# Reordering the halo's share of the first expert layer, and holding one weighting in the second

### What is the reference?

```python
def ffn(x, gate_w, w1, w2, w3):                  # 8 experts, 128 -> 64 -> 128, two chosen per row
    scores = softmax(x @ gate_w)
    top_scores, top_idx = top_k(scores, 2)
    scale = zeros((T, E)).at[rows, top_idx].set(top_scores)
    xs = scale.T[:, :, None] * x[None, :, :]
    h = silu(einsum('etd,edh->eth', xs, w1)) * einsum('etd,edh->eth', xs, w3)
    return einsum('eth,ehd->etd', h, w2).sum(axis=0)

x = x + 0.5 * ffn(layernorm(x), ...)
x = x + attention(layernorm(x), 16 heads of 8, |i - j| <= 64)
x = x + 0.5 * ffn(layernorm(x), ...)
```

### What was edited?

In SyncE's queue the lower half of w1 goes ahead of the neighbours' x. On VectorE the halo's norm stands behind the weighting of the own w1 products, and its choice of experts behind the first own hidden product; TensorE and ScalarE take the halo's transpose and gate product behind the own up and up3 products, and TensorE takes the halo's up3 product behind the own down products. The halo's second weighting no longer runs on GpSimd as `uu`: VectorE weights the w3 product instead (`v`), and `h = v * (th + 1) * u`. In the second expert layer GpSimd's second half weighting waits for the scales of the second tile, and VectorE takes the second tile's upper up product earlier.

```diff
--- before.py
+++ after.py
@@ -390,8 +390,8 @@
 def sync_program(nc, sp, d, m, j, a, f2):
 
     sp.dma_start(m.x0[:, INNER:HALO], d.x[:, INNER:HALO]).then_inc(m.in_x, 16)
+    sp.dma_start(m.w1[:, LOWER], d.w13[:, LOWER]).then_inc(m.in_w1, 16)
     sp.dma_start(m.x0[:, HALO], d.x[:, HALO]).then_inc(m.in_x_rest, 16)
-    sp.dma_start(m.w1[:, LOWER], d.w13[:, LOWER]).then_inc(m.in_w1, 16)
     sp.dma_start(m.w3[:, LOWER], d.w13[:, EH:EH + EH // 2]).then_inc(m.in_w3, 16)
     sp.dma_start(m.w[:, 0:EH], d.w[:, 0:EH]).then_inc(m.in_w2, 16)
     sp.dma_start(m.bands[:], d.bands).then_inc(m.in_bands, 16)
@@ -439,14 +439,12 @@
     pool.wait_ge(n1.s_ve, OWN_TILES)
     nc.gpsimd.tensor_tensor(n1.rstd[:, INNER:HALO, 0], n1.ve[:, INNER:HALO, 0], m.mhalf[:], ALU.pow
                             ).then_inc(n1.s_rstd, OWN_TILES)
+    scaled_twice(f1, INNER)
     rstd(n1, HALO)
-    scaled_twice(f1, INNER)
-    marked(n1, f1, HALO)
     pool.wait_ge(f1.s_g, INNER + 1)
     scaled_twice(f1, OUTER)
+    marked(n1, f1, HALO)
     rstd(n2, INNER)
-    pool.wait_ge(n2.s_xn, INNER + 1)
-    scaled_twice(f1, HALO)
     rstd(n2, OUTER)
 
     pool.wait_ge(j.s_k, 3)
@@ -484,6 +482,7 @@
     weighted_half(f2, 0, 0)
     rstd(n3, 1)
     gate_weights(f2, 1)
+    pool.wait_ge(f2.s_sc, 2)
     weighted_half(f2, 0, 1)
     weighted_half(f2, 1, 0)
     weighted_half(f2, 1, 1)
@@ -574,6 +573,23 @@
         dve.wait_ge(f.s_uu, t + 1)
         nc.vector.scalar_tensor_tensor(f.g[:, t, :], f.th[:, t, :], 1.0, f.uu[:, t, :], ALU.add, ALU.mult
                                        ).then_inc(f.s_g, 1)
+
+    def scaled_up3(f, t):
+        dve.wait_ge(f.s_b, t + 1)
+        nc.vector.tensor_tensor(by_expert(f.v[:, t, :]), by_expert(f.b[t]),
+                                f.sc[:, t, :].unsqueeze(1).broadcast_to([P, FH, E]), ALU.mult).then_inc(f.s_v, 1)
+
+
+    def added_once(f, t):
+        dve.wait_ge(f.s_th, t + 1)
+        nc.vector.scalar_tensor_tensor(f.g[:, t, :], f.th[:, t, :], 1.0, f.u[:, t, :], ALU.add, ALU.mult
+                                       ).then_inc(f.s_g, 1)
+
+    def hidden_from_scaled(f, t):
+        dve.wait_ge(f.s_g, t + 1)
+        dve.wait_ge(f.s_v, 1)
+        for half in (LOWER, UPPER):
+            nc.vector.tensor_tensor(f.h[:, t, half], f.v[:, t, half], f.g[:, t, half], ALU.mult).then_inc(f.s_h, 1)
 
     def hidden_from(f, t):
         dve.wait_ge(f.s_g, t + 1)
@@ -621,41 +637,40 @@
     centred(n1, m.x0, INNER)
     centred(n1, m.x0, OUTER)
     own_variances(n1)
-    dve.wait_ge(m.in_x_rest, 16)
-    stats(n1, m.x0, HALO)
-    moments(n1, HALO)
-
     dve.wait_ge(m.in_small, 16)
     largest(f1, INNER)
     lowered(f1, INNER)
-    centred(n1, m.x0, HALO)
     largest(f1, OUTER)
     lowered(f1, OUTER)
     places(f1, INNER)
     places(f1, OUTER)
-    variance(n1, HALO)
     own_marked(n1, f1)
     own_quotients(f1)
     scales(f1, INNER, INNER)
     gated(f1, INNER)
     scales(f1, OUTER, INNER)
     gated(f1, OUTER)
+    dve.wait_ge(m.in_x_rest, 16)
+    stats(n1, m.x0, HALO)
+    moments(n1, HALO)
+    centred(n1, m.x0, HALO)
+    variance(n1, HALO)
+    added(f1, INNER)
+    hidden_from(f1, INNER)
     largest(f1, HALO)
     lowered(f1, HALO)
     places(f1, HALO)
     placed(f1, HALO)
-    added(f1, INNER)
-    hidden_from(f1, INNER)
-    quotient(f1, HALO)
-    scales(f1, HALO, HALO)
     added(f1, OUTER)
     hidden_from(f1, OUTER)
     second_stats(INNER)
+    quotient(f1, HALO)
+    scales(f1, HALO, HALO)
     gated(f1, HALO)
     normalised(n2, m.x1, INNER)
     second_stats(OUTER)
+    scaled_up3(f1, HALO)
     normalised(n2, m.x1, OUTER)
-    added(f1, HALO)
 
 
     dve.wait_ge(m.in_wa, 16)
@@ -755,7 +770,8 @@
         nc.vector.scalar_tensor_tensor(f.hT[:, t, 2 * i:2 * i + 2, :].rearrange("p n q -> p (n q)"), f.th[:, t, half],
                                        1.0, f.ww[:, t, half], ALU.add, ALU.mult).then_inc(f.s_h[t], 1)
 
-    hidden_from(f1, HALO)
+    added_once(f1, HALO)
+    hidden_from_scaled(f1, HALO)
     dve.wait_ge(m.in_bands, 16)
     for quad in range(QUADS):
         extremes(quad)
@@ -792,10 +808,10 @@
     gated_half(f2, 0, 1)
     gate_scales(f2, 1)
     up_product_half(f2, 1, 0)
+    up_product_half(f2, 1, 1)
     turned_half(f2, 0, 0)
+    gated_half(f2, 1, 0)
     turned_half(f2, 0, 1)
-    gated_half(f2, 1, 0)
-    up_product_half(f2, 1, 1)
     gated_half(f2, 1, 1)
     residual(f2, m.x2, m.x3, 0)
     turned_half(f2, 1, 0)
@@ -841,13 +857,13 @@
 
     transposed(n1, f1.xnT[:, INNER, :], INNER)
     transposed(n1, f1.xnT[:, OUTER, :], OUTER)
-    transposed(n1, f1.xnT[:, HALO, :], HALO)
     exponentials(n1, f1, INNER)
     exponentials(n1, f1, OUTER)
     tanh(f1, INNER)
     tanh(f1, OUTER)
+    transposed(n1, f1.xnT[:, HALO, :], HALO)
+    hidden_transposed(f1, INNER)
     exponentials(n1, f1, HALO)
-    hidden_transposed(f1, INNER)
     hidden_transposed(f1, OUTER)
     tanh(f1, HALO)
     transposed(n2, j.xnT[:, INNER, :], INNER)
@@ -998,23 +1014,23 @@
     padded_logits(n1, f1, INNER)
     padded_logits(n1, f1, OUTER)
     idle(IDLE_GATE, 0)
-    transpose(n1, HALO)
     idle(IDLE_LOAD, 0)
     pe.wait_ge(m.in_w1, 32)
     up(f1, INNER)
     up(f1, OUTER)
-    logits(n1, f1, HALO)
     pe.wait_ge(m.in_w3, 32)
     up3(f1, INNER)
     up3(f1, OUTER)
+    transpose(n1, HALO)
+    logits(n1, f1, HALO)
     up(f1, HALO)
     hidden_transposes(f1, INNER)
-    pe.wait_ge(f1.s_ex, TILES)
-    up3(f1, HALO)
     pe.wait_ge(m.in_w2, 16)
     down(f1, INNER)
     hidden_transposes(f1, OUTER)
     down(f1, OUTER)
+    pe.wait_ge(f1.s_ex, TILES)
+    up3(f1, HALO)
 
 
     def project_queries(t):
```

### What did one profiled run look like?

One profiled execution on the slowest core, in us unless ns is written; L12 is line 12 of the kernel. 1 busy time (PEld: TensorE's weight loads), 2 busy tenths in 40 slices (PEclk: granted clock), 3 DMA queues, 4 the chain that ended last, 5 costly groups with the idle time before them and its releaser, 6 DMA issues.

```text
span 56.8 us, 1722 instructions; the slowest of 8 cores (56.4 to 56.8 us)
## 1 busy us (share of the span) xinstructions
PE 49.0 (86%) x635; PEld 32.2 (57%) x636; DVE 41.1 (72%) x182; ACT 31.0 (55%) x90; POOL 16.4 (29%) x33
## 2 busy tenths in 40 slices
PE   4999759999989999997949999999999997949530
PEld 1335234436667467775626666586757795917510
DVE  1074946999995796599990948997877869799620
ACT  0074321715254698967699794998972451744100
POOL 5805121794039227005400000000003206538200
PEclk9999999999999999999999999999999999999999
DMA  0682895000000000000000000000000000000101
GB/s 0 143 99 45 260 320 134 0 0 0 6 0 0 0 0 12 0 6 0 12 0 0 0 0 12 0 0 0 0 12 0 12 0 6 0 0 0 46 0 46
DMA packets 1880, 1.66 MB, mean 29 GB/s; under 512 B 336, under 2 KB 1616, under 8 KB 1872
## 3 DMA queue, kind: packets, MB, share of 16 engines
q1 hardware_dynamic: 1152, 0.95, 7.4%
q10 hardware_dynamic: 720, 0.60, 4.0%
HBM read 1.42 MB, written 0.13 MB: 27 GB/s over the span
## 4 chain that ended last, share of the span: by engine, by line
PE 44%; DVE 23%; DMA 11%; POOL 7%; issue 7%; ACT 2%; SPq 1%; DVEq 0%; POOLq 0%
DMA w<-in_w 11%; PE psum L1079 10%; PE psum L1065 6%; PE psum L1103 4%; PE psum L1110 4%; POOL n_rstd L408 3%; PE psum L1030 3%; PE psum L1127 3%; DVE f_g L575 2%; POOL f_uu L417 2%; DVE a_sc L677 2%; DVE f_u L742 2%; PE psum L1207 2%; PE psum L961 2%; DVE f_h L582 2%
## 5 line engine op out<-in xcount | busy, mean ns | idle before, releaser
L879 ACT ACTIVATE a_pr<-a_sc,a_mx 128x192 f32<-128x192 f32 x32 | 12.5, 448 | 1.3 <-DVE a_mx L677 1.1
L677 DVE CUSTOM_DVE_ANT_0 a_sc<-psum,bands 128x192 f32<-128x192 f32 x32 | 9.5, 353 | 1.6 <-PE psum L1065 1.4
L408 POOL TENSOR_TENSOR n_rstd<-n_ve,mhalf 128x1 f32<-128x1 f32 x6 | 3.3, 544 | 23.7 <-DVE n_ve L502 23.7
L1079 PE MATMUL psum<-ident,a_pr 128*128 128x128 f32 x48 | 7.5, 282 | 0.8 <-ACT a_pr L879 0.8
L1079 PEld LDWEIGHTS psum<-ident,a_pr 128*128 128x128 f32 x48 | 5.1, 140 | 2.8 <-ACT a_pr L879 2.6
L987 PE MATMUL psum<-const-bfloat16-1.0 128*128 128x512 bf16 x15 | 5.4, 487 | 0.9 <-PEq L1313 0.8
L684 DVE COPY a_pT<-psum 128x384 f32<-128x384 f32 x8 | 4.4, 551 | 0.5 <-PE psum L1079 0.5
L884 ACT ACTIVATE a_pT<-psum 128x384 f32<-128x384 f32 x8 | 3.9, 481 | 1.7 <-PE psum L1079 1.7
L1065 PE MATMUL psum<-k,qm 32*64 32x192 f32 x128 | 4.7, 347 | 0.0
L417 POOL TENSOR_TENSOR f_uu<-f_u,f_sc 128x512 f32<-128x512 f32 x3 | 3.8, 1272 | 2.7 <-DVE f_u L565 2.3
L834 ACT ACTIVATE f_hT<-psum 128x256 f32<-128x256 f32 x6 | 2.1, 383 | 3.3 <-PE psum L975 3.3
(11 more groups left out here) (108 smaller groups left out, 100.4 us busy)
## 6 DMA issues: line engine op xcount, KB each, us to landing
w<-in_w ACTq DMA_DIRECT2D x1, 259.5 KB, 6.9
w<-in_w ACTq DMA_DIRECT2D x2, 128.0 KB, 4.2
w<-in_w SPq DMA_DIRECT2D x2, 128.0 KB, 6.4
w<-in_w SPq DMA_DIRECT2D x1, 256.0 KB, 7.1
x<-in_x SPq DMA_DIRECT2D x1, 128.0 KB, 2.3
out<-x SPq DMA_DIRECT2D x2, 64.0 KB, 1.6
bands<-in_bands SPq DMA_DIRECT2D x1, 96.0 KB, 7.0
x<-in_x SPq DMA_DIRECT2D x1, 64.0 KB, 2.4
```

Of the source, the lines that this page charges most:

```text
L408: nc.gpsimd.tensor_tensor(n.rstd[:, t, :], n.ve[:, t, :], m.mhalf[:, 0:1], ALU.pow).then_inc(n.s_rstd, 1)
L677: nc.vector.tensor_tensor_reduce(out=a.sc[:, pair, at], in0=a.score[i][:, 0:KEYS], in1=m.bands[:, head // H, :], scale=-HD ** -0.5, scalar ...
L879: nc.scalar.activation(a.pr[:, pair, e * KEYS:(e + 1) * KEYS], a.sc[:, pair, e * KEYS:(e + 1) * KEYS], ACT.Exp, bias=a.mx[:, head:head + 1 ...
L1079: last = nc.tensor.transpose(a.pT_ps[pair % 2][:, n * P:(n + 1) * P], a.pr[:, pair, n * P:(n + 1) * P], m.ident)
```

### What were the times without the change?

| what | before |
|---|---|
| time, median of 3 runs | 59.31 us (58.94 to 59.69) |
| the profiled execution: its time | 58.53 us |
| the profiled execution: span of the slowest core | 56.8 us (all cores 56.4 to 56.8) |
| granted TensorE clock, mean of each core | 0.996 to 1.000 |
| busy: TensorE / VectorE / ScalarE / GpSimd | 86% / 72% / 55% / 29% of the span |
| chain that ended last | TensorE 44%, VectorE 23%, DMA 11%, GpSimd 7% |

### Did it help?

Change in run time: +0.82%.

The changed kernel takes 59.14 us (median of 20 runs); the kernel before, run beside it 20 times, takes 58.73 us. The ratio is 1.0082, with a 95% interval of 1.0057 to 1.0107: slower by 0.8%, where 0.9 us less had been forecast. Three executions of the changed kernel at 63 us and over, with one die at a lower granted clock, are left out of the ratio. The granted clock of the profiled run is 0.993 to 1.000 on every core (0.996 to 1.000 before).

The account below looks back on a forecast made before the run. The prediction took the weights to bound the first 20 us and TensorE from the attention to 46 us; 0.65 + 0.25 = 0.9 us off 59.31 gave 58.4 us, with a range of 57.7 to 59.2.

Parts of the forecast that it names:

- the earlier outer tile: Second norm: outer tile normalised about 1 us earlier; in-order centring and key products hold TensorE to some 0.65 us of that.
- the end: Second expert layer: held GpSimd weighting leaves VectorE alone during its scales, upper up product comes earlier; put at 0.25 us.
- The kernel waits for w1 at the start: First 20 us: w1's lower half lands at 7.76 us and holds the first products; issuing it earlier gives 0.42 us, probably more.
- The halo's transpose, copy and gate product cost an estimated 0.6 us behind up3: Halo's transpose, copy and logits, moved behind the own up3 products, take an estimated 0.6 us on TensorE.
- The halo's up3 moves ahead of the second norm's transpose, 1.02 us: Halo's up3, moved behind the own down products, stands 1.02 us on TensorE just ahead of the second norm's transpose.
- VectorE idles 0.94 us for the outer power, so the outer tile comes about 1 us earlier: Second norms: a VectorE product of about 0.7 us replaces GpSimd's 1.27 us weighting and fits into VectorE's 0.94 us idle.
- The held weighting and the new order gain 0.25 us at the end: Second expert layer: scales without GpSimd beside them (0.73 us against 0.35) and an earlier upper up product gain 0.25 us.
- The adverse case of the prediction: First layer: w3 lands no earlier, VectorE stalls about 1 us on halo logits; with halo's up3, about 60.6 us.

### Why was the prediction wrong?

The kernel became 0.8% slower (59.14 us against 58.73 us). **The main cause is that the halo's reordering, run alone, costs 1.2% (ratio 1.0123): it starts the own w3 products 0.80 us earlier and then spends 1.33 us more between them and the transpose of the inner tile's second norm.** The smaller cause is the second expert layer's part, which adds 0.19 us. Weighting the halo's w3 product on VectorE in place of GpSimd's second weighting gives 0.29 us. In sum, as means over the eight cores: -0.80 + 1.33 - 0.29 + 0.20 = +0.44 us.

The prediction's sum was 0.65 us for the earlier outer tile and 0.25 us for the end, and it put the halo's reordering at nothing: what the early start gives and what the later halo work costs were named, but no net of them was taken. That is the step that failed most. The net is a loss of 0.53 us. By the means, the two later orders behind the round trip make about 0.3 us of it, and the round trip itself, 1.0 us late for 0.80 us early, the other 0.2 us.

That 59.14 us comes close to the forecast 58.4 us is luck: the forecast was taken off 59.31 us, the median of three runs, where twenty runs give 58.73 us, and 0.9 us off that is 57.8 us.

In the rows below, the products with `w,f_xnT` are up (w1) and up3 (w3), those with `n_xn` transposes of a normalised tile, those with `small,f_xnT 128x8` the halo's gate product, those with `f_h` transposes of the hidden products, those with `f_hT` the down products (w2), and `const-bfloat16` filler products without a use of their own. Step by step:

**"The kernel waits for w1 at the start": true in the main of one core only.** The prediction read the chain of the slowest core, where w1's lower half landed at 7.76 us and the first up product began at 7.80 us, 1.43 us behind the start of the three filler products ahead of it. On four of the eight cores it began 0.65 us behind them and waited for no weight; on the other three 0.73, 0.75 and 0.90 us, so that w1 cost at most 0.25 us there. What held these cores was the halo's transpose, which waited for the halo's norm on VectorE and stood ahead of the fillers. Core 5 of the kernel before, whose w1 had landed at 1.72 + 4.9 = 6.6 us:

```profile
6.87 0.33 PE L949 MATMUL psum<-ident,n_xn 128*128 128x128 f32 x1 [0.35 <-DVE n_xn L512]
7.04 0.81 PE L987 MATMUL psum<-const-bfloat16-1.0 128*128 128x512 bf16 x3
7.69 1.02 PE L961 MATMUL psum<-w,f_xnT 128*128 128x512 f32 x2
```

Two runs show it. With only the order of the two loads put back, the first up product still began at 6.88 us (median of the cores); with the halo's norm, transpose and gate product put back as well, it began at 7.83 us. So the early start is real, 0.75 us in the mean, larger than the 0.42 us of the queue, and comes in the main from taking the halo off TensorE's early queue. What the queue order is worth in time stays open: without it the slowest core of one run waited 1.52 us for w1, but the ratio (0.998 to 1.031) is too wide.

**"The halo's transpose, copy and gate product cost an estimated 0.6 us behind up3": they cost 1.0 us.** TensorE's busy time in the stretch grew by 7.59 - 6.95 = 0.64 us, about the size of the estimate; what it lacked is the waiting, for TensorE's idle time there grew from 0.34 to 1.16 us. TensorE of core 5 of the changed kernel shows the round trip and the rest:

```profile
8.62 1.88 PE L982 MATMUL psum<-w,f_xnT 128*128 128x512 f32 x4
10.65 0.34 PE L965 MATMUL psum<-ident,n_xn 128*128 128x128 f32 x1 [0.15 <-DVE n_xn L511]
11.36 0.39 PE L969 MATMUL psum<-small,f_xnT 128*128 128x8 f32 x2 [0.36 <-ACT f_xnT L831]
11.60 1.10 PE L977 MATMUL psum<-w,f_xnT 128*128 128x512 f32 x2
12.54 0.60 PE L991 MATMUL psum<-ident,f_h 128*128 128x128 f32 x4
13.49 1.13 PE L997 MATMUL psum<-w,f_hT 128*128 128x128 f32 x8 [0.35 <-ACT f_hT L850]
14.46 0.60 PE L991 MATMUL psum<-ident,f_h 128*128 128x128 f32 x4
15.31 1.16 PE L997 MATMUL psum<-w,f_hT 128*128 128x128 f32 x8 [0.26 <-ACT f_hT L850]
16.30 1.02 PE L982 MATMUL psum<-w,f_xnT 128*128 128x512 f32 x2
```

Early on, ScalarE's copy of this trip ran while TensorE was at filler products; here each step of it is paid in full, with 0.15 us of waiting for VectorE and 0.36 us for ScalarE. With the trip, its norm and the order of the loads put back to the start, the stretch from the first up3 product to the second norm fell from 8.60 to 7.59 us, and the first product of keys and queries began about when it did in the changed kernel (21.11 against 21.14 us): the trip costs late at least what it had cost early.

**"The halo's up3 moves ahead of the second norm's transpose, 1.02 us": named, but not carried into the sum.** It no longer fills the wait for ScalarE's copy of the turned hidden products, so TensorE waits 0.35 and 0.26 us at the two groups of down products. Before, it stood for 0.14 us at the outer one alone, as TensorE of core 0 shows:

```profile
13.87 1.05 PE L981 MATMUL psum<-w,f_hT 128*128 128x128 f32 x8
14.78 0.77 PE L975 MATMUL psum<-ident,f_h 128*128 128x128 f32 x4
15.69 1.16 PE L981 MATMUL psum<-w,f_hT 128*128 128x128 f32 x8
17.05 0.33 PE L949 MATMUL psum<-ident,n_xn 128*128 128x128 f32 x1 [0.20 <-DVE n_xn L506]
```

Also, the halo's quotient and scales now stand between the inner second statistics and the normalised tile on VectorE. With the round trip put back, 7.59 - 7.27 = 0.32 us of the loss was still there. With these two orders alone put back, the stretch shrank by 0.4 to 0.5 us, of which 0.19 us came back before the first product of keys and queries, so 0.3 us was left. How the two orders share it was not run.

**"VectorE idles 0.94 us for the outer power, so the outer tile comes about 1 us earlier": it came 0.29 us earlier.** This step took the whole idle time for the price of GpSimd's weighting. The power itself, 0.54 us, stays on the path between the outer variance and the outer tile. With the weighted w3 product alone, the outer tile followed the inner one by 1.94 us in place of 2.23 us, and the first product of keys and queries came 0.29 us sooner behind the second norm, not 0.65 us. The kernel's ratio was 0.9974, with 0.991 to 1.004, so the gain is read from the stages and not from the time.

**"The held weighting and the new order gain 0.25 us at the end": they cost 0.19 us.** The first half of the step was right: the second tile's scales fell from 0.73 to 0.35 us. The step failed in what the held GpSimd work met next. The hold alone lengthened the end by 0.57 us (8.25 to 8.82 us from the second output projection to TensorE's last instruction): a pair of hidden products of VectorE, which had taken 0.75 us, took 1.70 us beside two weightings of GpSimd. VectorE's new order gave 0.38 us of it back. The clash was moved from the scales onto two longer instructions, which stand in VectorE's queue ahead of all the rest of the second tile's work.

**What held.** From the first product of keys and queries to the second output projection every kernel took 25.1 to 25.2 us, so that a gain or a loss of the head arrives at the end unchanged. The adverse case of the prediction, in which w3's lower half lands no earlier, the halo's gate product waits behind it and VectorE stalls on that for about 1 us, came on one core of eight, the slowest one of the profiled run, with 0.55 us:

```profile
12.60 0.17 DVE L516 MAX8 f_top<-psum 128x8 f32<-128x8 f32 x1 [0.55 <-PE psum L969]
```

On the other seven VectorE had no wait for the gate product in this place, and the loss came from TensorE's own waits and the late up3, which the case did name. Its price, 60.6 us, was too high.

### What carries over to other kernels?

Before a wait is taken for the bound, look at the same instruction on all cores: here the slowest core stood 0.6 us for a load, and the others at most 0.25 us, behind a transpose that held them all. A wait in the timeline is not the price of the last thing in its queue; subtract what would still run if that thing were gone. Work moved out of a stretch with filler into one where the engine is busy 95% of the time (6.95 of 7.29 us) is paid in full, with its round trips. And holding one engine's work to free another asks what it will run beside instead.

### What did the runs show of the hardware?

The same load in the same program landed at different times on the eight cores of one execution: w1's lower half, issued at 1.72 us in the kernel before, took 4.3 us on core 1 and 6.0 us on core 0.

VectorE's product of two SBUF operands was held up by a GpSimd product on SBUF for most of the time that they overlapped. In the kernel before with nothing but the held weighting added, the first such product began at 49.87 us beside a weighting that ran to 50.43 us, and took 0.84 us in place of 0.41 us, 0.43 us more for an overlap of 0.56 us:

```profile
49.87 0.84 DVE L756 SCALAR_TENSOR_TENSOR f_hT<-f_th,f_ww 128x256 f32<-128x256 f32 x1
```
